# A graph network on one core: fetched rows turned by two products, score one-hots loaded earlier, softmax on contiguous lines, bf16 zeroing

## The diff under test

Four things change. (1) The picked rows' three parts are turned in two products of a 128-column block (parts one and two side by side; part three beside zeros) in place of three of a 64-column block. The turned block has 128 rows, and the weights `w_now` stand in both halves, so that the product with the weights adds the parts up. (2) The score one-hots are stored pair by pair, so that a partition's two groups lie beside each other in memory; the first two pair buffers lie where the aggregation loop's end frees them, and they are loaded there for the next layer. (3) The softmax keeps its sums, maxima and weights of the loops in arrays whose slots are contiguous, where some passes before went over `filled` with a stride of four floats; one more wait stands between two products. The destination one-hots' first load waits until the turned loop weights have been read. (4) PSUM is zeroed by a product of bf16 zeros, not of fp32 zeros.

```diff
@@ sync: loads
                     sp.wait_ge(wcopied, l * HEADS + HEADS)
-                    sp.wait_ge(loops_ready, l + 1)
+                    sp.wait_ge(loops_turned, l * HEADS + HEADS)
...
                     for q in range(LB // 2):
-                        if q == 0:
+                        lo_hot_n, hi_hot_n = hots_n[q]
+
+                        sp.wait_ge(sj_read, l * NG + i * LB + 2 * q + 2)
+                        if q < 2:
+                            sp.wait_ge(sums_used, (l + 1) * NG + 2)
+                        else:
                             sp.wait_ge(s_src_ready, l + 1)
-
-                        sp.wait_ge(sj_read, l * NG + i * LB + 2 * q + 2)
-                        pair = slice(2 * q, 2 * q + 2)
-                        sp.dma_start(lo_hot_n[:, pair, :].bitcast(F32),
-                                     lohot_dram[bass.ds(i * LB + 2 * q, 2)].rearrange("g p s -> p g s")
+                        sp.dma_start(lo_hot_n[:].rearrange("p g s -> p (g s)").bitcast(F32),
+                                     lohot_dram[bass.ds(i * (LB // 2) + q, 1)].rearrange("o p g s -> (o p) (g s)")
                                      ).then_inc(hots_in[q], 16)
...
@@ tensor: the turn and the zeroing
                 pe.wait_ge(rows_split, l * NPE + i * PE_TURN + k + 1)
-                for part in range(3):
-                    mm = nc.tensor.matmul(pe_rowsT(k), src_parts[:, k % 2, part * D:(part + 1) * D],
-                                          ident16[:], start=(part == 0), stop=(part == 2), skip_group_check=True)
+                for half in range(2):
+                    mm = nc.tensor.matmul(pe_rowsT(k), src_parts[:, k % 2, half * P:(half + 1) * P],
+                                          ident16[:], start=(half == 0), stop=(half == 1), skip_group_check=True)
                 mm.then_inc(rows_turned, 1)
...
                     for u in range(G):
                         mm = nc.tensor.transpose(bank(4 + 2 * h + u // 4, P, NG, (u % 4) * NG),
-                                                 filled[0:NG, u * P:(u + 1) * P, HEADS + h], ident[0:NG, 0:NG])
+                                                 total[:, h, u * P:(u + 1) * P], ident[0:NG, 0:NG])
...
                 for k in range(NBANK):
-                    nc.tensor.matmul(bank(k, P, PER_BANK * ACC), zeros[:, 0:P], zeros[:, 0:PER_BANK * ACC],
+                    nc.tensor.matmul(bank(k, P, PER_BANK * ACC), nothing16[:], zeros[:, 0:BANK // 2].bitcast(BF16)[:, 0:PER_BANK * ACC],
                                      start=True, stop=True)
@@ vector: the softmax (in part)
-                    order.step(V.tensor_tensor_scan(terms[:, :, c], keep[:], terms[:, :, c], 0.0, ALU.mult, ALU.add))
+                    order.step(V.tensor_tensor_scan(total[:, c, :], keep[:], terms[:, :, c], 0.0, ALU.mult, ALU.add))
...
-                order.link(V.tensor_tensor(loops, loops, total, ALU.subtract))
+                order.link(V.tensor_tensor(running, loops, total, ALU.subtract))
                 V.memset(gate2[:], 0.0).then_inc(shifted, 1)
 
                 dve.wait_ge(exp_done, l + 1)
-                order.link(V.tensor_tensor(running, loops, scores, ALU.add))
+                order.link(V.tensor_tensor(total, running, scores, ALU.add))
...
-                    order.link(V.tensor_scalar(running[:, h, :], total[:, h, :], 1e-16, None, ALU.add))
-                    order.link(V.reciprocal(running[:, h, :], running[:, h, :]))
-                    last = V.tensor_tensor(loops[:, h, :], loops[:, h, :], running[:, h, :], ALU.mult)
+                    order.link(V.tensor_scalar(total[:, h, :], total[:, h, :], 1e-16, None, ALU.add))
+                    order.link(V.reciprocal(total[:, h, :], total[:, h, :]))
+                    order.step(V.tensor_tensor(scores[:, h, :], scores[:, h, :], total[:, h, :], ALU.mult))
+                    order.settle()
+                    last = V.tensor_tensor(total[:, h, :], running[:, h, :], total[:, h, :], ALU.mult)
                     if h == 1:
                         last.then_inc(loops_ready, 1)
-                    V.tensor_tensor(scores[:, h, :], scores[:, h, :], running[:, h, :],
-                                    ALU.mult).then_inc(weights_ready, 1)
+                    V.memset(gate2[:], 0.0).then_inc(weights_ready, 1)
@@ scalar: weights in both halves
-                nc.scalar.copy(w_now[:, 0:XC], w_ext[:, bass.ds(l, 1), :].rearrange("k o c -> k (o c)")).then_inc(w_now_in, 1)
+                nc.scalar.copy(w_now[0:D, 0:XC], w_ext[0:D, bass.ds(l, 1), :].rearrange("k o c -> k (o c)"))
+                nc.scalar.copy(w_now[D:P, 0:HEADS * D], w_ext[D:P, bass.ds(l, 1), 0:HEADS * D].rearrange("k o c -> k (o c)")
+                               ).then_inc(w_now_in, 1)
```

More of the change, by code:

```diff
@@ L103 @@
 LH = LB // 2
-PER_LAYER = 136
+PER_LAYER = 138
 FILL_ROWS = SL // P // 16
@@ L151, in build_gnn @@
     ce_dram = dram("ce_dram", [LAYERS, P, HEADS * NT])
-    lohot_dram = dram("lohot_dram", [NG, P, GS // 4])
-    hihot_dram = dram("hihot_dram", [NG, P, G * NB], BF16)
+    lohot_dram = dram("lohot_dram", [NG // 2, P, 2, GS // 4])
+    hihot_dram = dram("hihot_dram", [NG // 2, P, 2, G * NB], BF16)
     src_dram = dram("src_dram", [SL], U16)
@@ L191, in build_gnn @@
         iota_blk = sb("iota_blk", [P, NB])
-        w_now = sb("w_now", [D, XN])
+        w_now = sb("w_now", [P, XN])
         w_layer = w_now[:, 0:HEADS * D]
@@ L200, in build_gnn @@
         var = sb("var", [P, NB])
-        w_ext = sb("w_ext", [D, LAYERS, XC])
+        w_ext = sb("w_ext", [P, LAYERS, XC])
         w_out = sb("w_out", [LOOP + 1, LAYERS, D])
@@ L317, in build_gnn @@
             last_mask = sb("last_mask", [P, NB, P], FP8, zero)
-            src_parts = sb("src_parts", [P, 2, 3 * D], BF16, zero)
-            src_rowsT = sb("src_rowsT", [D, 2, P], F32, zero)
+            src_parts = sb("src_parts", [P, 2, 4 * D], BF16, zero)
+            src_rowsT = sb("src_rowsT", [P, 2, P], F32, zero)
             with ExitStack() as nodes:
@@ L329, in build_gnn @@
                 beyond = sb("beyond_h", [P, NB * XN - GS * 4], F32, stage)
-                lo_hot_n = sb("lo_hot_n", [P, LB, GS], FP8, stage)
-                hi_hot_n = sb("hi_hot_n", [P, LB, G * NB], BF16, stage)
+                hots_late = [(sb(f"lo_hot_n{q}", [P, 2, GS], FP8, stage), sb(f"hi_hot_n{q}", [P, 2, G * NB], BF16, stage))
+                             for q in range(2, LB // 2)]
+                beside = sb("beside_h", [P, NB * ACC + 4 - (LB // 2 - 2) * (GS // 2 + G * NB)], F32, stage)
+                hots_n = [(sb(f"lo_hot_n{q}", [P, 2, GS], FP8, stage), sb(f"hi_hot_n{q}", [P, 2, G * NB], BF16, stage))
+                          for q in range(2)] + hots_late
             with ExitStack() as stage:
@@ L497, in pe_rowsT @@
         def pe_rowsT(k):
-            return bank(5 + k % 2, D, P, 3 * D)
+            return bank(5 + k % 2, P, P, 3 * D)
         def pe_xt(k):
@@ L675, in _ @@
             sp.wait_ge(dve_stage, W1_ZEROED)
-            sp.dma_start(w_ext[:, :, 0:HEADS * D], L1_gnn_weights.rearrange("l i o -> i l o")).then_inc(w1_in, 16)
+            for k in range(2):
+                sp.dma_start(w_ext[k * D:(k + 1) * D, :, 0:HEADS * D],
+                             L1_gnn_weights.rearrange("l i o -> i l o")).then_inc(w1_in, 16)
             sp.dma_start(edge_nat[:], L1_gnn_edge_ws.rearrange("l c f -> c l f")).then_inc(w1_in, 16)
@@ L760, in _ @@
                     for q in range(LB // 2):
-                        if q == 0:
+                        lo_hot_n, hi_hot_n = hots_n[q]
[3 more added lines that the diff above has]
+                        else:
                             sp.wait_ge(s_src_ready, l + 1)
-                        sp.wait_ge(sj_read, l * NG + i * LB + 2 * q + 2)
-                        pair = slice(2 * q, 2 * q + 2)
-                        sp.dma_start(lo_hot_n[:, pair, :].bitcast(F32),
-                                     lohot_dram[bass.ds(i * LB + 2 * q, 2)].rearrange("g p s -> p g s")
+                        sp.dma_start(lo_hot_n[:].rearrange("p g s -> p (g s)").bitcast(F32),
+                                     lohot_dram[bass.ds(i * (LB // 2) + q, 1)].rearrange("o p g s -> (o p) (g s)")
                                      ).then_inc(hots_in[q], 16)
-                        sp.dma_start(hi_hot_n[:, pair, :],
-                                     hihot_dram[bass.ds(i * LB + 2 * q, 2)].rearrange("g p s -> p g s")
+                        sp.dma_start(hi_hot_n[:].rearrange("p g s -> p (g s)"),
+                                     hihot_dram[bass.ds(i * (LB // 2) + q, 1)].rearrange("o p g s -> (o p) (g s)")
                                      ).then_inc(hots_in[q], 16)
@@ L997, in add_up @@
                 scatter(TURN * G)
-            pe.wait_ge(w1_in, 16 * (4 + 2 * HEADS + HEADS * (LAYERS + 1)))
+            pe.wait_ge(w1_in, 16 * (5 + 2 * HEADS + HEADS * (LAYERS + 1)))
             pe.wait_ge(back_packed, (NRB + BACK) * UNITS)
```

(47 more changed lines are left out.)

## The computation

```python
def _gat_layer(x, src_f, dst_f, edge_attr_full, W, b, eW, eb, att):    # 5 layers, HEADS = 2, C = 64
    edge_emb = (edge_attr_full @ eW.T + eb).reshape(-1, HEADS, C)
    xt = x @ W
    x_j = xt[src_f].reshape(-1, HEADS, C) + edge_emb
    x_i = xt[dst_f].reshape(-1, HEADS, C)
    alpha = (jnp.concatenate([x_i, x_j], axis=-1) * att[None]).sum(-1)
    alpha = jax.nn.leaky_relu(alpha, NEG_SLOPE)
    amax = jax.ops.segment_max(alpha, dst_f, num_segments=N)[dst_f]
    ex = jnp.exp(alpha - amax)
    denom = jax.ops.segment_sum(ex, dst_f, num_segments=N)[dst_f] + 1e-16
    a = ex / denom
    out = jax.ops.segment_sum(x_j * a[..., None], dst_f, num_segments=N)
    return out.mean(axis=1) + b
```

## The kernel as it stood

| what | value |
| --- | --- |
| median of 3 executions | 7210.68 us (7199.41 to 7217.77) |
| profiled execution | 7209.19 us, span 7207.6 us |
| busy over the span | TensorE 76%, VectorE 63%, GpSimd 69%, ScalarE 18% |
| gathers into `ring` (L586) | 3320 of 968 ns; 999.1 us idle before them, 993.7 of it issue |

### Profiler output for the unedited kernel

One profiled execution on the slowest core, in us unless ns is written; L12 is line 12 of the kernel. 1 busy time (PEld: TensorE's weight loads), 2 busy tenths in 40 slices (PEclk: granted clock), 3 DMA queues, 4 the chain that ended last, 5 costly groups with the idle time before them and its releaser, 6 DMA issues.

```text
span 7207.6 us, 164854 instructions
## 1 busy us (share of the span) xinstructions
PE 5477.6 (76%) x54847; PEld 4713.6 (65%) x54848; DVE 4523.8 (63%) x11826; ACT 1326.9 (18%) x3093; POOL 5005.0 (69%) x5358
## 2 busy tenths in 40 slices
PE   4655555455444589997799996899967999879998
PEld 3544444344443568886678876788856888667887
DVE  8555555799888775445854457654567544585445
ACT  0000000155444111111112110111111111111211
POOL 0777776577777677775767757677756777576775
PEclk9555555555555689997899997999978999789998
DMA  4222233566666657775677756677755777567775
GB/s 88 61 72 68 72 74 82 153 216 224 199 198 195 200 168 237 233 239 156 182 222 239 235 185 187 182 240 231 241 147 171 238 232 240 159 182 226 236 234 189
DMA packets 895640, 1321.55 MB, mean 183 GB/s; under 512 B 394310, under 2 KB 585312, under 8 KB 893679
## 3 DMA queue, kind: packets, MB, share of 16 engines
q1 hardware_dynamic: 516758, 531.39, 23.7%
q10 hardware_dynamic: 215617, 528.74, 22.9%
q0 software_dynamic: 162656, 253.67, 14.4%
HBM read 1123.94 MB, written 189.31 MB: 182 GB/s over the span
## 4 chain that ended last, share of the span: by engine, by line
PE 42%; POOL 22%; issue 13%; DVE 11%; DMA 10%; DVEq 1%; SPq 0%; ACT 0%; POOLq 0%; ACTq 0%
PE ps L944 20%; POOL area L586 11%; PE ps L922 11%; POOL slots L556 11%; DMA onehot<-onehot_dram 7%; PE ps L960 4%; PE ps L953 3%; DVE picked_n L1540 2%; DVE sj_part L1546 2%; DMA hi_hot_n<-hihot_dram 1%; PE ps L1047 1%; DVE ps L1601 1%; PE ps L1068 1%; DMA fill_dram<-empty_fill 1%; PE ps L1082 1%
## 5 line engine op out<-in xcount | busy, mean ns | idle before, releaser
L586 POOL DMA_INDIRECT ring<-tab,idx_stage x3320 | 3215.3, 968 | 999.1 <-issue 993.7
L944 PE MATMUL ps<-h_parts,x_masks 128*128 128x192 bf16 x14000 | 1462.0, 250 | 0.0
L922 PE MATMUL ps<-sums_in,onehot 128*128 128x100 f32 x8320 | 1111.7, 281 | 97.6 <-DMA onehot<-onehot_dram 83.2
L1629 DVE TENSOR_TENSOR sums_in<-ea_in_sb,ps 128x256 f32<-128x256 f32 x520 | 219.9, 423 | 1532.9 <-PE ps L922 1065.7
L944 PEld LDWEIGHTS ps<-h_parts,x_masks 128*128 128x128 fp8e4 x14000 | 1096.4, 99 | 122.8 <-issue 5.7
L922 PEld LDWEIGHTS ps<-sums_in,onehot 128*128 128x128 f32 x8320 | 1019.0, 195 | 125.1 <-issue 122.1
L586 POOL DMA_INDIRECT area<-tab,idx_stage x832 | 807.7, 971 | 250.2 <-issue 248.6
L556 POOL DMA_INDIRECT slots<-payload,pos x806 | 795.9, 987 | 234.9 <-issue 223.3
L944 PE MATMUL ps<-h_parts,last_mask 128*128 128x192 bf16 x7000 | 728.7, 250 | 0.0
L880 PE MATMUL ps<-nothing 128*128 128x1 bf16 x1407 | 246.2, 175 | 609.4 <-DVE ea_turned L1430 212.5
L880 PEld LDWEIGHTS ps<-nothing 128*128 128x128 bf16 x1407 | 162.3, 115 | 741.3 <-DVE ea_turned L1430 243.2
(11 more groups left out here) (304 smaller groups left out, 7244.1 us busy)
## 6 DMA issues: line engine op xcount, KB each, us to landing
onehot<-onehot_dram SPq DMA_DIRECT2D x520, 512.0 KB
x_masks<-mask_dram ACTq DMA_DIRECT2D x550, 400.0 KB
last_mask<-mask_dram ACTq DMA_DIRECT2D x275, 400.0 KB
mask_dram<-mask_sb ACTq DMA_DIRECT2D x168, 400.0 KB
lo_hot_n<-lohot_dram SPq DMA_DIRECT2D x260, 256.0 KB
onehot_dram<-area ACTq DMA_DIRECT2D x104, 512.0 KB, 3.6
ring<-tab,idx_stage POOLq DMA_INDIRECT x3320
row_in<-rows_dram SPq DMA_DIRECT2D x75, 704.0 KB
```

Source lines behind the costliest of these rows:

```text
L586: pool.indirect_dma_start(ring_rows[:, starts[j] + n, :], None, table, bass.IndirectOffsetOnAxis(ap=idx_stage[:, t:t + 1], axis=0),).then_ ...
L922: return nc.tensor.matmul(ps[:].rearrange("p k c -> p (k c)")[:, bass.ds(off, sums_in.shape[1])], onehot, sums_in, start=False, stop=True, ...
L944: mm = nc.tensor.matmul(pe_rows(k), masks_sb[k % MASKS][:, b, :], h_parts[:, :, b, :], start=(b == 0), stop=(b == NB - 1), skip_group_chec ...
L1629: V.tensor_tensor(edge_sums[:, :, :, 0:EF], ea_in_sb[:, q, :].rearrange("p (t f) -> p t f", t=G).unsqueeze(2) .to_broadcast([P, G, HEADS, ...
```

## Forecast, written ahead of the run

The prediction took TensorE to bound the aggregation loop, and VectorE's softmax and TensorE to pace each other before it. Terms of 55, 60, 23 and 20 us sum to 158 us: about 7,052 us, predicted 7,050, 8 in 10 between 6,995 and 7,110.

## Timing with the edit

The kernel now needs 2.7% less time.

| kernel | median | of the kernel before |
| --- | --- | --- |
| before, beside it | 7214.23 us (7199.41 to 7232.78, 4 runs) | |
| changed | 7021.62 us (7020.18 to 7025.77, 4 runs) | 0.9733, 95% interval 0.9709 to 0.9756 |

The account below looks back on a forecast made before the run.

Parts of the forecast that it names:

- The turn: Aggregation loop: two products instead of three save 0.08 us of 840 tiles, 67 us, of which 55 us are kept.
- other units would eat part of the turn's gain: Aggregation loop: waits for one-hot loads, 16.7 us in a layer, grow when TensorE gets there sooner; 55 of 67 us stay.
- a rival under which the turn would give nothing: Aggregation loop held by one-hot loads and gathers, 842 of 960 us: about 7,110 us would remain; no chance of its own given.
- The score loop: Its start: the 4.0 us DMA stretch goes, the 14.8 us one loses perhaps 8 us; 12 us a layer, 60 us.
- The softmax: Between score and aggregation loops: four kinds of passes become contiguous, 5.5 us a layer, 4.5 let through: 23 us.
- The zeroing: Zeroing falls from 5.8 to about 1.4 us; a later first one-hot load eats some: 4 us a layer, 20 us.
- The lower clock: Aggregation loop: TensorE's granted clock falls from 0.98 to 0.90, costing some 270 us, near 7,320 us; slower given 0.03.

## Looking back

### Why the forecast held, and why three of its terms did not

The main cause of the 193 us is that the picked rows are now turned, and multiplied by the weights, in blocks of 128 rows and 128 columns, the shape of the products around them. Put back alone in the changed kernel, the old turn cost 128 us (7149.43 against 7021.62 us); put alone into the kernel before, the new turn gave 140 us (7221.96 to 7082.07 us).

- **The turn, forecast as 0.08 us of 840 tiles, 67 us, of which 55 us would stay, was mis-sized.** It was priced as one product of three, with a little taken back for the wider blocks. By the timelines TensorE gains 0.55 us a tile, as the time from one tile's first pick to the next one's fell from 4.12 to 3.57 us. Of that 0.18 us is the turn, 0.17 us the product with the weights, which lost no instruction, and 0.19 us the picks ahead of both. With a third product put in again, a block of zeros in full shape, the kernel took 7037.38 us, and the turn 0.16 us where two products took 0.11 us: the count is worth about 0.05 us a tile, the shape the rest. Before, the weight loads of picks, turn and weights stood idle for 468 us, 131 us of it ahead of each of the two small shapes with nothing to wait for; after, for 51 us. That a wider block costs something back showed nowhere: a block of the turn took 101 ns to load where it took 110 ns. The Trainium skill, "TensorEngine Tiling (Array Packing)", section "Key Properties", says that a change of the tiling mode drains TensorE. The trace agrees as far as idle time can show it: 0.16 us of the weight loads ahead of each small block in the timeline of before. By that rule the weights product would also have got cheaper, which the forecast left out. Turn and weights product were not put back one at a time, so their shares rest on the timelines.
- **That other units would eat part of the turn's gain was right in kind, but the forecast had the one-hot loads do it.** TensorE's busy time in the five aggregation loops fell by 332 us, from 3208 to 2876 us, but the time in which it was not busy there rose from 122 to 336 us, and the loops became only 117 us shorter. Its waits for the weighted rows account for most of that rise, from 13.4 to 181.4 us; those for one-hot loads went from 83.2 to 124.5 us. The weighted rows wait for GpSimd, which needs about 1.27 us for each of the 664 gathers of a layer, and after the change the chain runs through them. With 78 gathers a layer left out the changed kernel took 6842.32 us, its loops another 188 us less, while the kernel before did not move (ratio 0.9988, 0.9972 to 1.0004). So the gathers' pace was slack before and holds the loop now. The forecast had named the gathers as a rival under which the turn would give nothing; that came true in part.
- **The score loop, forecast at 60 us, gave 9 us.** Two stretches of waiting for score one-hots were to go or shrink. The early load did remove the first, about 4 us a layer. But the picks on VectorE do not start before it has split the node rows into bf16 parts twice, 1.82 us each with a cast of ScalarE between, which it does at that moment in both kernels: from the last score cast to the first pick it took 6.75 us before and 5.99 us after in the second layer. The second stretch was to lose 8 us by fewer and longer runs, and did not: it took 14.82 us before and 14.61 us after, though the kernel's DMA packets fell from 895,640 to 829,410 for the same bytes. The next pairs' loads still go out beside the load that fills the softmax's lines (`filled`, 1,664 KB): TensorE stood 11.57 us for them after the change, 11.47 us before. In the timeline after:

```profile
3356.45 1.83 DVE L1540 TENSOR_TENSOR node_out<-node_out,h_parts 128x1600 f32<-128x1600 f32 x1 [1.59 <-ACT h_parts L1837]
3358.79 2.02 DVE L1548 TENSOR_TENSOR picked_n<-ps,hi_hot_n 128x400 f32<-128x400 f32 x4 [0.39 <-issue]
3360.12 0.33 SPq L773 DMA_DIRECT2D lo_hot_n<-lohot_dram  x1
3360.27 0.34 ACTq L1846 DMA_DIRECT2D filled<-fill_dram  x1
3375.44 0.18 PE L887 MATMUL ps<-nothing 128*128 128x1 bf16 x1 [11.57 <-DMA hi_hot_n<-hihot_dram]
```

  The picks (L1548) start 0.5 us behind the second split (L1540), not behind a load; the first pair of the next round (L773) leaves 0.15 us ahead of that load (L1846), and TensorE has its one-hots 15.3 us later. The early load alone was not run; this reading rests on the two traces. That the 9 us do not come from the turn is shown: with the new turn alone the stage stayed at 663.7 us.
- **The softmax, forecast at 23 us, gave 40 us.** With the old turn put back in the changed kernel, the stage was still 31.7 us shorter than before, 6.3 us a layer where 4.5 were forecast; the passes that changed became 7.2 us a layer shorter in the second layer's timelines, where 5.5 were estimated. With the new turn alone it fell by 11.1 us; TensorE's first 21 tiles run beside it and its transposes stand behind them, so the likely reason is that they are done sooner. The term left out that second part. The Trainium skill, "SBUF — State Buffer", section "Door 1: The DMA port swizzle (why `[64,N]` ≈ `[32,N]`)", states 16-byte lines in the buffer, with a penalty for each access to a new line. The trace fits it for the add, 3.81 us at a stride of four floats and 2.30 us without, and shows no penalty for the running sums, which took 2.28 us with the stride (L1558) and 2.27 us over contiguous lines (L1501).
- **The zeroing was right**: 20 us were forecast and 21.5 us measured, from 31.9 to 10.4 us.
- **The lower clock, named as the way to a slower kernel, came in part, and no loss from it shows**: in the later part of the second layer's loop the mean granted clock was 0.93 of full speed where it had been 0.98, and the loop still became shorter. It fell with the waits for gathered rows: with 78 gathers a layer left out it was 0.98 there again. (The forecast's price for a fall to 0.90, some 270 us, should have been some 300 us, as 0.98 over 0.90 is 1.09.)

That the total came close to the forecast (7050 us) is in part luck: the score loop's term was 51 us too large, and the turn's (55 forecast, 117 us measured in the aggregation loop) and the softmax's together were 79 us too small.

### What to carry to other kernels

Where a few products with 64 rows or columns stand among full 128 by 128 ones, look at the idle time before the weight loads with no cause named; filling the small blocks up to the full shape, even with zeros, can be worth more than dropping a product: three full blocks took 0.16 us here, three narrow ones 0.29 us. Before an engine is made faster, work out how long the next one in line needs for the same stage: here the gathers had little slack, and the loop became 117 us shorter where TensorE's busy time fell by 332 us. A load put earlier pays only if nothing else, such as another engine's own work at that moment, opens the same gate.

### What the runs showed of the hardware that was not expected

- A change of the stationary block's shape and back cost TensorE about 0.2 to 0.3 us here: the weights product with 64 rows held it for 0.42 us, and the eight picks ahead of it took 0.10 us longer; with 128 rows it held it for 0.25 us.
- A third full product of 128 columns, bf16, added 0.05 to 0.06 us.
- With gathers issued back to back, GpSimd took about 1.27 us for each (0.97 us busy and 0.30 us of issue).
